# Edge aggregation by half-buckets of 63 nodes, with products in column halves of the array

## The chip, the cores and the metric

The program runs on one core of one Trainium2 chip. The metric is the device time of one execution in microseconds. Engines are named as in the profile: PE is TensorE (PEld its weight loads), DVE is VectorE, ACT is ScalarE, POOL is GpSimd, SP is SyncE.

## What is computed

Two layers of a graph transformer on 3125 nodes with 256 features. An edge list of 53,125 pairs (25,000 drawn pairs in both directions, and one loop on each node) is shared by both layers. Each layer adds a graph part, a mixing part and a feed-forward part. The change touches the graph parts:

```python
# layer 0: weighted sum of gathered rows, then a filter
XF = jnp.matmul(x, filters)
msgs = edge_weight[:, None] * XF[edge_col]
out = jax.ops.segment_sum(msgs, edge_row, num_segments=N_NODES)
...
# layer 1: an MLP on 8 edge attributes gives four weights wA..wD of 64
m0a = wA * es * sh0
m0b = wD * jnp.einsum('eud,ed->eu', ev, sh1) * INV_SQRT3
m1a = wB[:, :, None] * es[:, :, None] * sh1[:, None, :]
m1b = wC[:, :, None] * ev * sh0[:, :, None]
ns = jax.ops.segment_sum(mid_s, src, num_segments=N)
nv = jax.ops.segment_sum(mid_v, src, num_segments=N)
deg = jax.ops.segment_sum(jnp.ones((src.shape[0],), node_hiddens.dtype), src, num_segments=N)
os_ = ns @ w2_s * inv2 + sc_s
ov = jnp.einsum('nud,uv->nvd', nv, w2_v) * inv2 + sc_v
```

## The kernel before

The kernel is a row of stages, each a block with its own instruction list for each engine and a barrier between them. Nodes stand in 25 tiles of 125 rows. Times are those of the profiled execution.

**sort_and_first_norm (0 to 646 us).** Edges are put into 25 buckets of 125 source nodes. L346 marks the edges of each bucket, L452 counts them by matmul, a prefix scan (L361) and a rounding to pairs of tiles give each bucket its first tile. The rank loop takes three matmuls a bucket (L461 to L463) and two DVE operations (L384, L387) to give each edge its position. POOL then writes 416 groups of 128 edge records to HBM by indirect DMA (L310). A tile is 128 edges; `ST` = 464 is their number, padding included. `bucket_of` holds the bucket of each pair of tiles.

**first_edges (646 to 1281 us).** For each of the 464 tiles POOL gathers 128 rows of `z` (L555) into one of 16 slots. The row numbers come from two small rings that DVE refills each 8 tiles (L541). ACT scales the rows by the edge weight (L670). DVE builds the one-hots of four tiles at once (L711, 4x125 columns), and PE sums the rows of a tile onto 125 nodes (L794, 257 columns, the last for the degree); two tiles share a PSUM bank and accumulate. DVE then reads the bucket (`value_load`, L729) and adds 125x257 onto `acc` (L732), once for each pair of tiles. Beside this PE, ACT and DVE run the edge MLP of layer 1 in groups of four tiles (L762, L767, L774, L782, evacuated by L724), and store its weights.

**combine_first (1281 to 1335 us).** 25 node tiles: ACT copies, four transposes (L894), filter matmuls (L905, L908), norm. **Slices and mix (1335 to 2077 us)** follow.

**second_edges (2077 to 2773 us).** DVE clears `acc` (L1980), then for each pair of tiles: products of gathered rows and edge weights (L1998, L2001 twice), one value_load (L2009) and one add of 125x512 (L2012). ACT scales the one-hots by three edge components (L1970, three a tile). PE clears a bank with a zero matmul (L2045), then a tile takes one matmul of 256 columns (L2046) and three of 128 (L2050). POOL gathers with L555 again, from rings.

**second_nodes (2773 to 2850 us).** For each of the 25 node tiles: three scaled copies on ACT (L2112, L2114, L2116), four transposes (L2181), a copy out of PSUM (L2150), four matmuls of 64 columns (L2191) and an add (L2156). **Routing and experts** end the program.

In every stage an engine takes its instructions in the order in which they are written, and semaphores tie the engines. Each fp32 matmul stands in the trace as two records.

## Time and profile before

| | us |
|---|---|
| median of 3 runs | 3239.2 |
| lowest and highest | 3236.84, 3247.19 |
| the profiled execution | 3249.45 |
| its span | 3247.6 |
| sort_and_first_norm | 0 to 646 |
| first_edges | 646 to 1281 |
| second_edges | 2077 to 2773 |
| second_nodes | 2773 to 2850 |

Over the span PE is busy 72%, DVE 56%, POOL 47% and ACT 35%. These are means over stages whose limits differ, so the reader should take each stage apart. "Idle before" in a row is time in which the engine stood still before its operation, followed by what released it; "issue" means that nothing in the profile was waited for.

### The profile page before, as it was taken

The page shows a single profiled execution, that of the slowest core. Times are in us where ns is not written, and L with a number is a line of the kernel's source. Part 1 is how long each engine was busy: PE and PEld are TensorE (multiplying, and loading weights), DVE is VectorE, ACT ScalarE, POOL GpSimd, SP SyncE. Part 2 cuts the span into 40 slices and gives each one's busy share as a digit, 9 for nine tenths or more (in the row PEclk, how much of TensorE's full clock was granted, in tenths as well). Part 3 has the DMA queues.
Part 4 walks back from the last instruction along what each step waited for, and adds up shares of the span by engine and source line. Part 5 has one row for each costly group of instructions (what it writes and reads, how often), then busy time and mean ns, then how long its engine had stood idle before and what let it go on. Part 6 is the DMA issues. An engine that isn't in the chain of part 4 may idle for free. (4 is left out here: it accounts for less than half of the span.)

```text
span 3247.6 us, 47053 instructions
## 1 busy us (share of the span) xinstructions
PE 2340.3 (72%) x11969; PEld 1700.0 (52%) x11969; DVE 1810.6 (56%) x3449; ACT 1148.3 (35%) x3331; POOL 1517.3 (47%) x1540
## 2 busy tenths in 40 slices
PE   4430000089999998896787699799999999846997
PEld 1420000055555555675343488677777777844665
DVE  7610000055555554694699788687777777476332
ACT  0000000045555554241333100166666666521333
POOL 1877777667777774000000000177766666002554
PEclk6555555589999998897899899899999999558999
DMA  3100000056666666000111455466666667032333
GB/s 138 44 6 6 6 6 6 16 201 204 199 205 200 203 199 131 8 0 19 31 37 34 87 109 112 134 186 181 183 181 181 181 182 161 9 132 85 59 57 48
DMA packets 168627, 338.29 MB, mean 104 GB/s; under 512 B 40808, under 2 KB 103515, under 8 KB 168024
## 3 DMA queue, kind: packets, MB, share of 16 engines
q1 hardware_dynamic: 99928, 197.35, 19.7%
q0 software_dynamic: 68608, 139.81, 17.6%
q8 instruction: 47, 0.77, 0.1%
q14 instruction: 44, 0.36, 0.0%
HBM read 244.06 MB, written 92.96 MB: 104 GB/s over the span
## 5 line engine op out<-in xcount | busy, mean ns | idle before, releaser
L555 POOL DMA_INDIRECT e_g<-y_rows,e_idx x464 | 468.1, 1009 | 211.4 <-issue 125.3
L1970 ACT ACTIVATE e_ohs<-e_oh,rec 128x125 f32<-128x125 f32 x1392 | 454.1, 389 | 239.8 <-PE bank L2050 182.6
L555 POOL DMA_INDIRECT g<-z_rows,idx_ring x464 | 457.5, 986 | 158.3 <-issue 127.6
L310 POOL DMA_INDIRECT rec_sorted<-rec_ring,row_ring x416 | 422.9, 1017 | 134.8 <-issue 121.9
L2050 PEld LDWEIGHTS bank<-e_prod,e_ohs 128*125 128x125 f32 x2784 | 378.1, 188 | 26.3
L762 PE MATMUL bank<-ident,e_attr 128*32 128x128 f32 x116 | 33.8, 291 | 493.4 <-DVE e_w L705 471.8
L2050 PE MATMUL bank<-e_prod,e_ohs 128*125 128x128 f32 x2784 | 380.9, 273 | 0.0
L2046 PE MATMUL bank<-e_prod,e_oh 128*125 128x256 f32 x928 | 300.6, 406 | 0.0
L794 PE MATMUL bank<-g,oh 128*125 128x257 f32 x928 | 291.3, 416 | 5.1 <-ACT g L670 5.1
L762 PEld LDWEIGHTS bank<-ident,e_attr 128*32 128x32 f32 x116 | 11.2, 97 | 539.1 <-DVE e_w L705 472.6
L670 ACT ACTIVATE g<-g,rec 128x256 f32<-128x256 f32 x464 | 234.1, 505 | 105.5 <-DMA g<-z_rows,idx_ring 101.1
L732 DVE TENSOR_TENSOR acc<-acc,bank 125x257 f32 x232 | 98.2, 423 | 298.1 <-PE bank L794 286.4
L701 DVE TENSOR_TENSOR x<-x,z 125x6400 f32<-125x6400 f32 x1 | 6.8, 6826 | 450.5 <-PEq L168 450.5
L2001 DVE TENSOR_TENSOR e_prod<-e_w,e_g 128x384 f32<-128x384 f32 x464 | 239.9, 558 | 0.0
L1958 POOL MEMSET e_nil<- 1x512 bf16 x1 | 0.5, 514 | 511.7 <-POOLq L1360 511.7
L2012 DVE TENSOR_TENSOR acc<-acc,bank 125x512 f32 x232 | 159.6, 688 | 134.0 <-PE bank L2050 127.7
L794 PEld LDWEIGHTS bank<-g,oh 128*125 128x125 f32 x928 | 159.6, 192 | 100.4 <-issue 49.4
L650 ACT COPY e_attr<-rec 128x32 f32 (+1 forms) x116 | 23.7, 205 | 491.0 <-DMA rec<-rec_sorted 491.0
L1895 PE MATMUL bank<-mx_work,mx_bd 128*128 128x250 f32 (+1 forms) x832 | 176.1, 369 | 18.2 <-DVE mx_work L1740 18.2
L1895 PEld LDWEIGHTS bank<-mx_work,mx_bd 128*128 128x128 f32 x832 | 154.4, 192 | 36.3 <-DVE mx_work L1740 19.0
L782 PE MATMUL bank<-e_w,e_h 64*128 64x256 f32 x928 | 167.1, 438 | 0.0
L2046 PEld LDWEIGHTS bank<-e_prod,e_oh 128*125 128x125 f32 x928 | 137.3, 187 | 52.9 <-issue 52.9
(417 smaller groups left out, 4381.4 us busy)
## 6 DMA issues: line engine op xcount, KB each, us to landing
w_rows<-e_wout SPq DMA_DIRECT2D x116, 512.0 KB, 3.2
e_w<-w_rows SPq DMA_DIRECT2D x116, 512.0 KB, 3.8
mx_shf<-q_rows SPq DMA_DIRECT2D x192, 125.0 KB, 3.2
ex_w<-in_L_ffn_W SPq DMA_DIRECT2D x16, 512.0 KB, 10.2
rec<-rec_sorted SPq DMA_DIRECT2D x2, 3712.0 KB, 12.1
g<-z_rows,idx_ring POOLq DMA_INDIRECT x464, 3.6
e_g<-y_rows,e_idx POOLq DMA_INDIRECT x464, 3.9
rec_sorted<-rec_ring,row_ring POOLq DMA_INDIRECT x416, 2.1
```

The lines of the kernel that those rows point to most:

```text
L310: nc.gpsimd.indirect_dma_start(out=c.rec_dram, out_offset=bass.IndirectOffsetOnAxis(ap=row_ring[h][0:n, u:u + 1], axis=0), in_=rec_ring[h] ...
L555: nc.gpsimd.indirect_dma_start(out=slots[h * HALF + u], out_offset=None, in_=table, in_offset=bass.IndirectOffsetOnAxis(ap=idx_ring[h][:, ...
L670: nc.scalar.activation(g[:, u, 0:D], g[:, u, 0:D], ACT.Copy, scale=flat(rec, j)[:, R_W:R_W + 1]).then_inc(s_weighed, 1)
L732: v.tensor_tensor(flat(acc, b), flat(acc, b), bank[u // 2 % 2][0:NP_, 0:D + 1], ALU.add).then_inc(s_acc, 1)
L782: r = mm(bank[(2 if k % 2 == 0 else 6) + h][:, pair * 4 * MUL:(pair + 1) * 4 * MUL], h2[half, k % GR, pair * P:pair * P + P], w3[half, :], ...
L794: nc.tensor.matmul(bank[u // 2 % 2][0:NP_, 0:D + 1], oh[:, u % (2 * OG), :], g[:, u, :], start=u % 2 == 0, stop=u % 2 == 1).then_inc(s_mm, 1)
L1895: mm(bank[i % 2][:, 0:w], bd[:, half, s, :], work[:, i % 2, s * QC:s * QC + w], start=s == 0, stop=False)
L1970: r = nc.scalar.activation(ohs[:, u % 4, d, :], oh[:, u % (2 * OG), :], ACT.Copy, scale=flat(rec, j)[:, R_SH + 1 + d:R_SH + 2 + d])
L2001: r = v.tensor_tensor(to[:, t, 1:7, :].rearrange("p (b d) f -> p b d f", b=2), bcast(w[:, u + t, 1:3, :].unsqueeze(2), [P, 2, 3, MUL]), bc ...
L2012: v.tensor_tensor(flat(acc, b), flat(acc, b), bank[u // 2 % 8][0:NP_, :], ALU.add).then_inc(s_acc, 1)
L2046: mm(to[:, 0:4 * MUL], oh[:, u % (2 * OG), :], of[:, 0:4, :].rearrange("p b f -> p (b f)"), start=False, stop=False)
L2050: r = mm(to8[:, 4:6 + d:1 + d, :], ohs[:, u % 4, d, :], of[:, 4 + d:8:3 - d, :], start=False, stop=u % 2 == 1 and d == 2)
```

## The change

The 25 buckets become 50 half-buckets: of each node tile of 125 the first 63 and the last 62. Every tile now belongs to one half-bucket. `ST` stays 464. Consequences through the stages:

- The sort marks, counts and ranks 50 buckets. The count matmul gives 114 rows, so that the high and the low part of an offset stand on separate partitions and one matmul instead of two adds them. Edges of other buckets get a large negative number by the triangle matrix, and DVE takes one maximum from PSUM a bucket. ACT makes `pick_row` instead of DVE.
- One-hots are 64 wide. In first_edges a tile takes two products of 129 columns, one in PE columns 0 to 63 and one in 64 to 127; the add is 128x129 and has its own value_load, once a tile.
- Row numbers for the gathers are converted once into `dst_all`. POOL's gathers are unrolled and wait only for free slots, each eight tiles. Layer 1 uses the same list.
- combine_first is unrolled and transposes `acc` directly; ACT copies go, the degree is collected by matmul at the end.
- second_edges has no zero matmul; the low half takes 256 columns, the high half 128 and four times 64. The add is 128x256, once a tile, each with a value_load; eight banks serve eight tiles.
- second_nodes is unrolled. Sixteen 64x64 matmuls against the identity, on diagonal quarters of the array, take the place of the four transposes; the copy out of PSUM is split between DVE and ACT, and the scale by degree moves into the last add.

```diff
-SQ = (E + NT * (2 * P - 1)) // (2 * P)
-ST = 2 * SQ
+HB = 63
+MB = 64
+NK = 2 * NT
+KH2 = 64 + NK
+BIG = 65536.0
+ST = (E + NK * (P - 1)) // P
...
-            for b in range(NT):
+            for b in range(NK):
                 dve.wait_ge(s_rank, b + 1)
-                r = v.tensor_tensor(part[:, :], bank[b % 2][:, 0:ET], inb[:, b, :], ALU.mult)
-                r.then_inc(s_rank_used, 1)
                 dve.wait_ge(s_rank_used, b + 1)
-                link(v.tensor_tensor(pos[:, :], pos[:, :], part[:, :], ALU.add))
+                v.tensor_tensor(pos[:, :], pos[:, :], bank[b % 2][:, 0:ET], ALU.max).then_inc(s_rank_used, 1)
...
                 mm(bank[b % 2][:, 0:ET], ltri_b[:, :], inb[:, b, :], start=True, stop=False)
-                mm(bank[b % 2][:, 0:ET], pick_row[:, b, :], off_hi[:, :], start=False, stop=False)
-                mm(bank[b % 2][:, 0:ET], pick_row[:, b, :], off_lo[:, :], start=False, stop=True).then_inc(s_rank, 1)
+                mm(bank[b % 2][:, 0:ET], pick_row[0:KH2, b, :], off_hl[:, :], start=False, stop=True).then_inc(s_rank, 1)
...
-    with pool.Fori(1, ST // UN) as i:
-        half(i, 0, True)
-        half(i, 1, True)
+    for j in range(ST):
+        if j >= UN and j % HALF == 0:
+            pool.wait_ge(s_used, (j - HALF) // per)
+        nc.gpsimd.indirect_dma_start(
+            out=slots[j % UN], out_offset=None, in_=table,
+            in_offset=bass.IndirectOffsetOnAxis(ap=c.dst_all[:, j:j + 1], axis=0)).then_inc(s_got[j % UN], 16)
...
             def add(i, u):
-                q = i * (UN // 2) + u // 2
-                b = dve.value_load(c.bucket_of[0:1, bass.ds(q, 1)], min_val=0, max_val=NT)
-                dve.wait_ge(s_mm, q * 2 + 2)
-                dve.wait_ge(s_acc, q + 1)
-                v.tensor_tensor(flat(acc, b), flat(acc, b), bank[u // 2 % 2][0:NP_, 0:D + 1],
-                                ALU.add).then_inc(s_acc, 1)
+                j = i * UN + u
+                b = dve.value_load(c.bucket_of[0:1, bass.ds(j, 1)], min_val=0, max_val=NK)
+                dve.wait_ge(s_mm, j + 1)
+                dve.wait_ge(s_acc, j + 1)
+                v.tensor_tensor(flat(acc, b), flat(acc, b), bank[u % 2][:, 0:P + 1], ALU.add).then_inc(s_acc, 1)
...
-                nc.tensor.matmul(bank[u // 2 % 2][0:NP_, 0:D + 1], oh[:, u % (2 * OG), :], g[:, u, :],
-                                 start=u % 2 == 0, stop=u % 2 == 1).then_inc(s_mm, 1)
+                for side in range(2):
+                    at = slice(side * MB, (side + 1) * MB)
+                    r = mm(bank[u % 2][at, 0:P + 1], oh[:, u % (2 * OG), :], g[:, u, side * P:(side + 1) * P + 1],
+                           start=True, stop=True)
+                r.then_inc(s_mm, 1)
...
+                low, high, of = bank[u % 8][0:MB, :], bank[u % 8][MB:P, :], prod[:, u % 4, :, :]
+                pe.wait_ge(s_ohs, j + 1)
+                mm(low[:, 0:4 * MUL], oh[:, u % (2 * OG), :], of[:, 0:4, :].rearrange("p b f -> p (b f)"),
+                   start=True, stop=True)
+                mm(high[:, 0:2 * MUL].rearrange("p (b f) -> p b f", f=MUL), ohs[:, u % 4, 0, :], of[:, 4:8:3, :],
+                   start=True, stop=False)
+                for d in range(1, 3):
+                    mm(high[:, (1 + d) * MUL:(2 + d) * MUL], ohs[:, u % 4, d, :], of[:, 7, :], start=False, stop=False)
+                for d in range(1, 3):
+                    r = mm(high[:, 0:MUL], ohs[:, u % 4, d, :], of[:, 4 + d, :], start=False, stop=d == 2)
...
+                for h in range(2):
+                    for k in range(4):
+                        for side in range(2):
+                            at = slice(side * MB, (side + 1) * MB)
+                            r = nc.tensor.matmul(bank[2 * (t % 2) + h][at, k * MB:(k + 1) * MB],
+                                                 acc[at, 2 * t + h, k * MUL:(k + 1) * MUL], c.ident[at, at],
+                                                 start=True, stop=True)
```

What stands in DVE's queue in first_edges, for a group of four tiles, before. `bucket_of` is the table of buckets, `bank` a PSUM bank, `e_wout` the edge weights to be stored; the two ISA rows belong to the value_load, the third carries the waits of the add:

```order
L711 TENSOR_TENSOR oh<-iota,rec 128x500
L729 TENSOR_LOAD bucket_of
L729 ISA x2
L732 ISA [waits s_e0_acc,s_e0_mm]
L732 TENSOR_TENSOR acc<-acc,bank 125x257
L724 TENSOR_TENSOR e_wout<-bank,rec 128x2x256 [waits e0_s_wt]
L724 TENSOR_TENSOR e_wout<-bank,rec 128x2x256
L729 TENSOR_LOAD bucket_of
L729 ISA x2
L732 ISA [waits s_e0_acc,s_e0_mm]
L732 TENSOR_TENSOR acc<-acc,bank 125x257
```

And after, from the one-hots to the load for the third of the four adds:

```order
L712 TENSOR_TENSOR oh<-iota,rec 128x256
L730 TENSOR_LOAD bucket_of
L730 ISA x2
L733 ISA [waits s_e0_acc,s_e0_mm]
L733 TENSOR_TENSOR acc<-acc,bank 128x129
L730 TENSOR_LOAD bucket_of
L730 ISA x2
L733 ISA [waits s_e0_acc,s_e0_mm]
L733 TENSOR_TENSOR acc<-acc,bank 128x129
L725 TENSOR_TENSOR e_wout<-bank,rec 128x2x256 [waits e0_s_wt]
L730 TENSOR_LOAD bucket_of
L730 ISA x2
```

A group had two value_loads and two adds; now it has four of each, and two evacuations still stand between them.

PE's queue in second_nodes, one node tile and the next, before (`sn_rows` are the scaled rows, `sn_cols` their transposes):

```order
L2181 MATMUL bank<-ident,sn_rows 128x125 [waits sl_s_in,sl_s_fold]
L2181 MATMUL bank<-ident,sn_rows 128x125 x3
L2191 MATMUL bank<-sn_w,sn_cols 125x64 [waits sl_s_in]
L2191 MATMUL bank<-sn_w,sn_cols 125x64 x3
L2181 MATMUL bank<-ident,sn_rows 128x125 [waits sl_s_in,sl_s_fold]
L2181 MATMUL bank<-ident,sn_rows 128x125 x3
```

And after:

```order
L2180 MATMUL bank<-ident,acc 64x64 [waits cf_s_add,cf_s_mm]
L2180 MATMUL bank<-ident,acc 64x64 x15
L2195 MATMUL bank<-sn_w,sn_cols 125x64 [waits cf_s_add,cf_s_mm]
L2195 MATMUL bank<-sn_w,sn_cols 125x64 x3
L2180 MATMUL bank<-ident,acc 64x64 [waits cf_s_add,cf_s_mm]
L2180 MATMUL bank<-ident,acc 64x64 x15
```

Four transposes of 125 columns became sixteen products of 64 columns; the four matmuls with the weights stay.

## Rows read from the trace of the kernel before

**Rows 1.** Windows by stage: us, busy us of each engine, granted clock, DMA share, GB/s.

```profile
33.00:66.00 33.00, 32.43 (x77) 5.75 (x77) 30.44 (x54) 0.00 (x0) 0.00 (x0) 0.50 0.39 154
664.00:1262.00 598.00, 558.24 (x2626) 342.23 (x2626) 308.59 (x624) 319.56 (x912) 455.42 (x463) 0.97 0.64 198
1281.00:1335.00 54.00, 46.38 (x300) 42.70 (x300) 38.78 (x104) 19.00 (x53) 0.14 (x1) 0.91 0.02 5
2091.00:2756.00 665.00, 628.07 (x3860) 515.64 (x3860) 523.24 (x1083) 448.14 (x1374) 467.23 (x464) 0.99 0.62 180
2781.00:2846.00 65.00, 63.43 (x300) 61.54 (x300) 27.29 (x50) 41.55 (x171) 0.00 (x0) 0.50 0.00 0
```

**Rows 2.** Line L555: ns min/median/max, first and last start; then by window.

```profile
L555 POOL DMA_INDIRECT g<-z_rows,idx_ring x464: 947/953/1408, 662.1 to 1261.5; - x155
L555 POOL DMA_INDIRECT e_g<-y_rows,e_idx x464: 948/957/1422, 2091.7 to 2755.9; - x155
...
L555 POOL DMA_INDIRECT g<-z_rows,idx_ring x463 | 456.2, 985 | 142.9 <-issue 127.6 <-DVE idx_ring L541 8.8 <-PE bank L794 6.5
L555 POOL DMA_INDIRECT e_g<-y_rows,e_idx x464 | 468.1, 1009 | 211.4 <-issue 125.3 <-DVE e_idx L541 85.1 <-DVE e_prod L2001 0.9
```

**Rows 3.** Timeline of DVE in first_edges: start, us, operation, idle before it.

```profile
909.02 0.67 DVE L711 TENSOR_TENSOR oh<-iota,rec 128x500 f32<-128x500 f32 x1
910.05 0.42 DVE L732 TENSOR_TENSOR acc<-acc,bank 125x257 f32 x1 [0.36 <-PE bank L794]
```

**Rows 4.** The ends of both edge stages: windows, ACT's timeline, last adds.

```profile
1240.00:1260.00 20.00, 15.35 (x64) 8.94 (x63) 7.13 (x15) 7.65 (x22) 14.91 (x16) 0.91 0.97 120
...
1269.76 0.51 ACT L670 ACTIVATE g<-g,rec 128x256 f32<-128x256 f32 x1 [1.22 <-DMA g<-z_rows,idx_ring]
1278.02 0.51 ACT L670 ACTIVATE g<-g,rec 128x256 f32<-128x256 f32 x1 [1.92 <-DMA g<-z_rows,idx_ring]
...
1279.94 0.42 DVE L732 TENSOR_TENSOR acc<-acc,bank 125x257 f32 x1 [3.34 <-PE bank L794]
...
2772.29 0.69 DVE L2012 TENSOR_TENSOR acc<-acc,bank 125x512 f32 x1 [2.18 <-PE bank L2050]
```

**Rows 5.** The start of second_edges, timeline of POOL and of DVE.

```profile
2091.72 0.96 POOL L555 DMA_INDIRECT e_g<-y_rows,e_idx  x1 [14.31 <-DVE e_idx L541]
2092.98 0.96 POOL L555 DMA_INDIRECT e_g<-y_rows,e_idx  x1 [0.30 <-issue]
...
2079.74 11.15 DVE L1980 MEMSET acc<- 125x13312 f32 x1 [3.11 <-issue]
...
2095.78 0.43 DVE L1998 TENSOR_TENSOR e_prod<-e_w,e_g 128x256 f32<-128x256 f32 x1 [4.29 <-DMA e_g<-y_rows,e_idx]
```

**Rows 6.** Timeline of DVE in second_edges, then its queue's load of one bucket number.

```profile
2307.82 0.42 DVE L1998 TENSOR_TENSOR e_prod<-e_w,e_g 128x256 f32<-128x256 f32 x1
2308.15 1.02 DVE L2001 TENSOR_TENSOR e_prod<-e_w,e_g 128x384 f32<-128x384 f32 x2
2309.12 0.69 DVE L2012 TENSOR_TENSOR acc<-acc,bank 125x512 f32 x1
2309.72 0.42 DVE L1998 TENSOR_TENSOR e_prod<-e_w,e_g 128x256 f32<-128x256 f32 x1
...
L2009 DVEq TENSOR_LOAD <-bucket_of x1: 303/303/303, 2309.5 to 2309.5; - x1
```

**Rows 7.** Timeline of PE in second_edges, and in mix (four column groups of 32).

```profile
2303.72 0.70 PE L2046 MATMUL bank<-e_prod,e_oh 128*125 128x256 f32 x2
2304.26 0.82 PE L2050 MATMUL bank<-e_prod,e_ohs 128*125 128x128 f32 x6
...
L1843 PE MATMUL bank<-mx_ke,mx_kv x16: 315/315/315, 1595.8 to 1596.2; 125*32 125x65 f32 x16
```

**Rows 8.** The sort: the count matmuls, and DVE's operations in the rank loop.

```profile
L452 PE MATMUL bank<-inb,pick x25: 339/339/554, 16.0 to 22.1; 128*25 128x416 bf16 x25
...
L384 DVE TENSOR_TENSOR part<-bank,inb 128x416 f32<-128x416 f32 x25 | 14.8, 592 | 1.6 <-PE bank L463 0.6
```

More of the change, by code:

```diff
@@ L324, in _ @@
         def _(act):
+            act.wait_ge(s_const, 3)
+            for lo in (0, 64):
+                half = slice(lo, lo + 64)
+                nc.scalar.copy(pick_row[half, :, :], bcast(c.ident[half, lo:lo + NK].unsqueeze(2), [64, NK, P])) \
+                    .then_inc(s_pick, 1)
             act.wait_ge(s_var, 1)
@@ L889, in _ @@
         def _(pe):
[L890 to L900 removed]
+            mm = nc.tensor.matmul
@@ L918, in slice_weights @@
+            for h in range(2):
+                r = mm(bank[6][0:NP_, 0:NT], place[MB:P, h, :], acc[MB:P, h:NK + h:2, P], start=h == 0, stop=h == 1)
+            r.then_inc(s_deg, 1)
 def slice_weights(c, swt, tokens):
@@ L1911, in second_edges @@
     nc, bank = c.nc, c.bank
-    HALF = UN // 2
     OG = 4
```

414 lines of the change are left out of this document (196 added, 218 removed).

## The prediction

> **What bounds the kernel now.** I read the windows by stage first. In both edge stages PE, DVE and POOL all look loaded, so busy shares do not settle it [rows 1]. The gathers do: in first_edges 464 of them start between 662.1 and 1261.5, one each 1.295 us, of which 0.985 is work and most of the rest a step of 0.30 that waits for nothing; only some 15 us of the stage are waits for DVE or PE [rows 2, 5]. POOL bounds first_edges. In second_edges the gathers start each 1.435 us. The same two terms make 1.009 + 0.30 = 1.31; the rest is waiting, 85.1 us, for DVE to write row numbers into a ring [rows 2]. DVE does so behind adds that wait for PE, which is busy 628 of 665 us at 2.4 GHz (granted clock 0.99) [rows 1]. So there a loop over three engines, with PE as its fullest, sets the pace. second_nodes is PE at 1.2 GHz (granted 0.50), busy 63.4 of 65 us [rows 1].
>
> Both edge stages have a tail. The seeded edges fill 446 of 464 tiles; the last 18 gather 128 copies of row 0, and DMA goes to a share of 0.97 in the window where that begins [rows 4]. ACT's scaling of these tiles comes four tiles in 8.25 us, 2.07 each [rows 4]. Counting the same edges into half-buckets gives 443 tiles, so 21 are in the tail after.
>
> **The sort.** The count doubles to 50 matmuls. Before, they took 6.1 us for 25 [rows 8]: which fits the two lengths in the row: eleven at about 0.35 and fourteen at 0.175. 50 of them take 11 x 0.35 + 39 x 0.175 = 10.7, so +4.5; the DVE cast of 3.5 us ahead of them goes to ACT, and 1.2 us of new small DVE operations come in: +2.2 in sum. Bound: 50 x 0.35 would be +9. In the rank loop two DVE operations of 592 ns in a chain, 1.257 a bucket, become one chained operation for each of twice as many buckets; PE runs two matmuls of 416 columns, 0.69 at 1.2 GHz [rows 1, 8]. So 50 x 0.60 to 50 x 0.70 against 31.4: -1.4 to +3.6, I take +2. Wider bucket tables add 0.5. The sort: **+4.7**, all ahead of the first scatter. The scatters themselves are unchanged in number and kind.
>
> **first_edges.** POOL stays the bound. Without pressure a gather is 0.953 + 0.30 = 1.257 [rows 2, 5]; the mean of 0.985 comes from single long ones, which I expect to be rarer as DVE's one-hot operation halves. I take 1.275 (bounds 1.257 and 1.295). To the end of the full tiles: 662.1 + 443 x 1.275 = 1226.9, against 662.1 + 446 x 1.295 = 1239.5. From there to the last add it was 40.4 us; three more tail tiles at 2.07 make 46.6. End 1273.5 against 1279.9 [rows 4]: **-6.4**.
>
> What could be late next is DVE's queue. A value_load and its add cost the queue 1.03 us, read off the start of the one-hots to that of the add behind it [rows 3]. Four of these, two evacuations of which half is hidden behind the next load, and the one-hots' dispatch are about 4.8 us for four tiles, 1.20 a tile: just under 1.275. PE's load falls or stays: its two products of 129 columns stream together as many columns as one of 257, so if the halves overlap a tile gains 0.2 us, and if not it loses nothing.
>
> **combine_first.** Four transposes stay four, and PE, busy 46 of 54 us, bounds it [rows 1]; a shorter start gives **-0.5**. Slices, mix and the end: nothing.
>
> **second_edges, the start.** The first gather waited 14.3 us, behind the clearing of `acc` for 11.15 us [rows 5]. Now it waits for nothing: some 14 us earlier. But products still wait for the clearing, and gather 16 needs the slot of tile 0, freed with seven others. The first products come when clearing and one-hots end, about 2091.5 instead of 2095.8; eight tiles later, near 2101.5, POOL goes on. Its line becomes 2101.5 + (j - 16) x 1.31, or 2080.5 + 1.31 j.
>
> **second_edges, the pace.** POOL's is 1.31, the terms of before without the wait for a ring. DVE must be under it. In the rows the bucket's load starts at 2309.5, before the products queued ahead of it start at 2309.72, so it is hidden there; the products take 1.30 (2307.82 to 2309.12) [rows 6]. The second add waits for the first to be complete: 0.6 behind it (the self-wait; between 0.42 and 1.03). The add itself, 256 columns, holds the engine 0.35. So a pair is 1.30 + 0.6 + 0.4 = 2.3, or 2.65 with one-hots of 0.35: 1.24 a tile, 1.27 with loop steps. Close, but below. ACT has 0.389 x 3 a tile for 125 columns, fewer now. PE: a pass of 128 columns takes 0.109 (six in 0.65), 256 columns 0.215 [rows 7]. The high half is 128 + 4 x 64 = 384 columns, twice, 0.65; the low half, 0.43, runs beside it if the halves overlap, and the sum is 1.08 if not. Both are under 1.31 at 2.4 GHz. At 1.2 GHz they are 1.3 and 2.2. The end of the full tiles is 2080.5 + 443 x 1.31 = 2660.8 against 2091.7 + 446 x 1.435 = 2731.7; the tail was 40.6 and becomes 46.8: last add 2707.6 against 2772.3. **-64.7**. Bounds: 1.29 a tile (-74) and 1.43 (-8).
>
> Do the halves overlap? In mix 16 products of 65 columns start within 0.4 us [rows 7]; one by one, at half the time of a 128-column pass, they would take 0.88 even at 2.4 GHz. They use four groups of 32 PE columns and the same rows, as the halves do. The Trainium skill ("TensorE: Matmul & The Clock Gate", Part 3, The mechanism) says that a weight load overlaps matmuls in flight only when it goes to other rows. By that each load of this change would be exposed; the trace disagrees, since the six passes of L2050, with six loads onto the same rows, take 0.82 in all. What it would cost is rival F.
>
> **second_nodes.** Before, 12 records a tile of 0.211 each (63.43 / 300), 2.54 us [rows 1]. The eight of L2191 stay: 1.69. The four transposes give way to 32 records of 64 columns; at 1.2 GHz one is 0.109 (half the columns of a 128-column pass at half the clock), and with two quarters of the array working side by side 16 x 0.109 = 1.74. With 0.15 for changes between shapes a tile is 3.6. 25 x (3.6 - 2.54) = +26.5; the first transposes now run during the wait for weights, -1.5. **+25** (bounds +20, and +68 if the quarters do not overlap).
>
> **Sum.** +4.7 - 6.4 - 0.5 - 64.7 + 25 = -41.9. Span 3247.6 - 41.9 = 3205.7. The profiled execution was 3249.45 with that span, 10 above the median of 3239.2; moved by the same amount the median gives **3197**.
>
> **Rivals.**
>
> A. *DVE's queue becomes the bound in first_edges.* If the evacuations hide nothing, four tiles cost 4 x 1.03 + 2 x 0.60 = 5.3, 1.33 a tile, +24 on the sum: about 3221. For it: DVE's slack is 6%, and PE may run only two banks ahead. Against: 16 slots smooth the jitter. Chance 0.15.
>
> B. *The queue's load is not hidden in second_edges either* (the slower end). If the second add comes 1.03 behind the first and the next products wait too, a pair is 1.30 + 1.03 + 0.35 and half a one-hot, 2.85, or 1.43 a tile. Then second_edges gains only some 4 us of its start, and with A the sum is +4.7 + 18 - 0.5 - 4 + 25 = +43: 3282. It decides from about 0.9 us between two adds of a pair. Against it stands the load that began before the products did [rows 6]. Chance 0.05.
>
> C. *The nodes' stage warms up.* If the clock were granted in full, PE would need half, 1.8, and the copies and adds would set about 2.0 a tile: 25 x (2.0 - 2.54) = -13.5 instead of +26.5. Sum -82: 3157. For it: the change puts real products where transposes stood. The Trainium skill (the same page, Part 4: PE-mode transpose) says that transpose mode does not count as busy in the same way for the clock. Against: combine_first also has four transposes a tile and a granted clock of 0.91; and eight of twelve records before were plain matmuls, at 0.50 throughout [rows 1]. Chance 0.14.
>
> D. *The clock falls in the edge stages.* PE will be in use about half of the time in second_edges instead of 94%, and it did fall at the end of first_edges, to 0.91 in that window [rows 4]. If it falls and the halves overlap, 1.3 a tile from PE joins POOL's 1.31 and the pace is some 1.36: +22, 3219. If it falls and they do not, PE needs 2.2 a tile and it ends far above 3300. Against: the full PE that this makes would bring the clock back. Chances 0.08 and 0.03.
>
> E. *The change does not do what it says for PE* (halves one after the other, 2.4 GHz): 1.08 a tile is hidden by POOL in second_edges, and only the quarters in second_nodes show it: +43, 3240, no change. Chance 0.06.
>
> F. *Weight loads are exposed*, since both halves load the rows that the other streams through. A load of 125 columns is busy 0.134 (515.64 / 3860) [rows 1], one of 64 about half, 0.067: twelve a tile make 0.8, and PE needs 0.65 + 0.8 to 1.08 + 0.8. At 1.7 second_edges ends 119 us later than before, and first_edges' PE goes to some 1.5 a tile, +97: about 3480. The rows of L2050 speak against it. Chance 0.02.
>
> **How the numbers follow.** The forecast has 0.47, A 0.15, C 0.14, D 0.08 + 0.03, E 0.06, B 0.05, F 0.02. Range: 3155, just below C, to 3237, below E; outside lie E, B, F and the heavy D, 0.16, and the edges of the others. The forecast's own bounds come from the paces: 1.257 in first_edges and 1.29 in second_edges give 3180, 1.295 and 1.34 give 3219. About 0.3% (10 us) is what a measurement of this kernel can tell from no change. Faster by more: forecast, A, C and the light D, 0.84. Within: E, 0.06. Slower: B, F and the heavy D, 0.10.
>
> **What would show it.** First gather to last in first_edges over 463: 1.27 to 1.28 right, 1.33 means A. Second_edges 1.31, with no waits of L555 for DVE; two adds of a pair 0.6 apart, or 1.03 for B. Granted clock near 1.0 in both. The two products of one tile in first_edges starting a few ns apart. second_nodes at 0.50 and 3.6 us a tile, or near 2.0 for C. The scatters starting 4.7 us later. The prediction is wrong if DVE's idle time in the edge stages is gone, or if PE's clock is not that of before.

## The result: half a per cent or less, where 1.3 was forecast

| | before | changed |
|---|---|---|
| median of 7 runs each, one chip | 3241.5 us | 3228.0 us |
| lowest and highest | 3236.8, 3247.2 | 3210.6, 3231.0 |
| profiled execution, span | 3249.5, 3247.6 | 3228.0, 3226.2 |

The ratio is 0.995 with a 95% interval of 0.993 to 0.997: faster by 13 us, where 42 were forecast (3197). On two further chips the same pair gave 1.002 (0.999 to 1.004) and 1.001 (0.999 to 1.003). So the change gains half a per cent on one chip and nothing on two. The profile of before that the forecast started from was 8 us above the median of its kernel, so the two profiles stand 21.4 us apart where the medians stand 13.5 apart. Of the 28 us between forecast and measurement, 20.5 lie in the stages below and 8 in that starting point. One execution below, 3256.5 us of the run with bf16 products ahead of second_nodes, was in a slower state: it is in that run's median of 3210.6 us, which is 3203.8 without it, but in no ratio.

Where the 21.4 us between the two profiles lie, read from starts of the same operations in both:

| stretch | before | changed | difference | forecast |
|---|---|---|---|---|
| start to first gather of first_edges | 662.1 | 664.2 | +2.1 | +4.7 |
| first gather to last add of first_edges | 617.8 | 623.0 | +5.2 | -6.4 |
| on to the clearing of `acc` in second_edges | 799.8 | 799.6 | -0.2 | -0.5 |
| clearing to last add of second_edges | 692.6 | 633.3 | -59.3 | -64.7 |
| on to the last add of second_nodes | 74.0 | 101.5 | +27.5 | +25 |
| on to the end | 401.3 | 404.6 | +3.3 | 0 |

The largest miss is first_edges, 11.6 us. The windows of the changed kernel, to be held against [rows 1] (us, busy us of PE, PEld, DVE, ACT and POOL, granted clock, DMA share, GB/s):

```profile
664.00:1240.00 576.00, 502.68 (x3382) 271.35 (x3382) 305.39 (x759) 304.72 (x878) 423.13 (x443) 0.94 0.61 199
2110.00:2650.00 540.00, 331.24 (x4920) 304.05 (x4920) 455.79 (x1129) 316.84 (x1232) 416.27 (x407) 0.99 0.65 199
2731.00:2821.00 90.00, 90.00 (x939) 84.51 (x937) 21.71 (x48) 25.36 (x120) 0.00 (x0) 0.50 0.01 1
```

In second_edges PE is no longer the fullest engine: 331 of 540 us against 628 of 665. In first_edges PE has more slack too, but its clock is 0.94. The gathers, against [rows 2] (first by line, then what the engine waited for before them in both stages together):

```profile
L564 POOL DMA_INDIRECT g<-z_rows,dst_all x464: 947/953/1273, 664.2 to 1266.4; - x155
L564 POOL DMA_INDIRECT e_g<-y_rows,dst_all x464: 949/978/1579, 2084.6 to 2702.2; - x155
...
  PE bank L787: 27.4, 31
  DVE dst_all L708: 14.9, 1
  DVE e_prod L2012: 3.4, 3
```

In first_edges the pace is (1266.4 - 664.2) / 463 = 1.301 us, a little slower than before, although the mean gather did get shorter:

```profile
L564 POOL DMA_INDIRECT g<-z_rows,dst_all x443 | 423.9, 957 | 167.5 <-issue 125.3 <-PE bank L787 27.4 <-DVE dst_all L708 14.9
L564 POOL DMA_INDIRECT e_g<-y_rows,dst_all x407 | 417.5, 1026 | 124.0 <-issue 123.4 <-DVE e_prod L2012 0.6
```

0.957 + 0.30 is 1.257, the floor that the prediction named, times 463 is 582 us. The gathers took 602: 443 us of work, 132 us of steps of 0.30, and 27.4 us in which POOL waited for PE to free a slot. The steps are fewer than the gathers, as a wait takes the place of one. Of the 27.4 us, 18.2 lie in eight waits of more than 1 us, and in the 10 us ahead of each of these the granted clock was between 0.58 and 0.86. The other 23 waits, 9.2 us, are shorter. This is the worst place, first as windows:

```profile
820.00:840.00 20.00, 17.71 (x120) 9.70 (x119) 10.90 (x28) 10.29 (x31) 13.92 (x15) 0.91 0.60 199
840.00:860.00 20.00, 19.47 (x89) 10.21 (x86) 8.80 (x22) 7.19 (x21) 13.06 (x15) 0.57 0.57 190
```

And the two longest waits of POOL, in its timeline (start, us, operation, idle before it):

```profile
852.14 0.95 POOL L564 DMA_INDIRECT g<-z_rows,dst_all  x1 [2.98 <-PE bank L787]
...
865.30 0.95 POOL L564 DMA_INDIRECT g<-z_rows,dst_all  x1 [3.32 <-PE bank L787]
```

The clock falls to 0.57, PE is busy all the time and does less (89 records in 20 us, not 120), and the next two groups of gathers come 3 us late. PE's timeline at the lower clock, one group of four tiles from one transpose of the edge attributes (L755) to the next (granted clock 0.50 from 846 to 854):

```profile
846.75 0.39 PE L755 MATMUL bank<-ident,e_attr 128*32 128x128 f32 x1
847.08 1.23 PE L775 MATMUL bank<-e_w,e_h 64*128 64x256 f32 x4
...
854.00 0.40 PE L755 MATMUL bank<-ident,e_attr 128*32 128x128 f32 x1
```

7.25 us for four tiles, 1.81 a tile against POOL's 1.257. How well the stage makes up for it at 2.4 GHz is what the experiments ask.

What went as forecast: the two halves of a product do run side by side. PE in second_edges, the low half (L2048) and the high half (L2050) of one tile start 10 ns apart, and six products take 0.51 us (2298.60 to 2299.11):

```profile
2298.60 0.42 PE L2048 MATMUL bank<-e_prod,e_oh 128*64 128x256 f32 x1 [1.75 <-DVE e_prod L2012]
2298.61 0.43 PE L2050 MATMUL bank<-e_prod,e_ohs 128*64 128x128 f32 x2
...
2299.11 0.43 PE L2048 MATMUL bank<-e_prod,e_oh 128*64 128x256 f32 x1
```

The second add of a pair comes 0.63 behind the first, not 1.03, against [rows 6]:

```profile
2300.78 0.41 DVE L2023 TENSOR_TENSOR acc<-acc,bank 128x256 f32 x1
2301.41 0.42 DVE L2023 TENSOR_TENSOR acc<-acc,bank 128x256 f32 x1 [0.21 <-DVE acc L2023]
```

And the nodes' stage, PE's timeline: 1.90 for the sixteen products (two records each), 1.87 for the four behind, 3.77 us a tile where 3.6 was forecast, all at clock 0.50. The 24 tiles from 2731.1 to 2821.0 keep that pace.

```profile
2751.88 1.97 PE L2180 MATMUL bank<-ident,acc 64*64 64x64 f32 x32
2753.78 1.94 PE L2195 MATMUL bank<-sn_w,sn_cols 128*125 128x64 f32 x8
2755.65 1.97 PE L2180 MATMUL bank<-ident,acc 64*64 64x64 f32 x32
```

### The profile page after: what moved, and what is told of

It reads as the page before. It is cut to its first block and busy times, and to the rows that moved or that the text cites. A ratio compares the mean times of both kernels' runs of the same rounds, so it can differ in the third digit from the quotient of the medians.

```text
span 3226.2 us, 56361 instructions
## 1 busy us (share of the span) xinstructions
PE 2076.8 (64%) x15275; PEld 1495.1 (46%) x15275; DVE 1798.4 (56%) x3851; ACT 1037.8 (32%) x3259; POOL 1510.3 (47%) x1543
## 5 line engine op out<-in xcount | busy, mean ns | idle before, releaser
L564 POOL DMA_INDIRECT e_g<-y_rows,dst_all x464 | 475.2, 1024 | 655.5 <-POOLq L1377 511.9
L564 POOL DMA_INDIRECT g<-z_rows,dst_all x464 | 444.1, 957 | 173.9 <-issue 131.7
L1981 ACT ACTIVATE e_ohs<-e_oh,rec 128x64 f32<-128x64 f32 x1392 | 359.0, 335 | 276.1 <-PE bank L2055 133.5
L2048 PE MATMUL bank<-e_prod,e_oh 128*64 128x256 f32 x928 | 280.5, 418 | 253.8 <-DVE e_prod L2012 228.5
L755 PE MATMUL bank<-ident,e_attr 128*32 128x128 f32 x116 | 34.4, 296 | 476.9 <-DVE e_w L705 470.1
L733 DVE TENSOR_TENSOR acc<-acc,bank 128x129 f32 x464 | 134.4, 290 | 285.3 <-PE bank L787 221.9
L787 PE MATMUL bank<-g,oh 128*64 128x129 f32 x1856 | 212.8, 310 | 74.2 <-DVE acc L733 58.3
L755 PEld LDWEIGHTS bank<-ident,e_attr 128*32 128x32 f32 x116 | 11.1, 96 | 501.3 <-DVE e_w L705 470.8
L2023 DVE TENSOR_TENSOR acc<-acc,bank 128x256 f32 x464 | 193.3, 417 | 61.1 <-DVE acc L2023 59.3
L2048 PEld LDWEIGHTS bank<-e_prod,e_oh 128*64 128x64 f32 x928 | 91.2, 138 | 285.2 <-ACT e_ohs L1981 246.5
L2050 PE MATMUL bank<-e_prod,e_ohs 128*64 128x128 f32 x928 | 195.6, 294 | 0.0
L2055 PE MATMUL bank<-e_prod,e_ohs 128*64 128x64 f32 x1856 | 190.1, 227 | 0.0
L2053 PE MATMUL bank<-e_prod,e_ohs 128*64 128x64 f32 x1856 | 189.0, 226 | 0.0
L2053 PEld LDWEIGHTS bank<-e_prod,e_ohs 128*64 128x64 f32 x1856 | 175.4, 142 | 0.0
## 6 DMA issues: line engine op xcount, KB each, us to landing
rec<-rec_sorted SPq DMA_DIRECT2D x2, 3712.0 KB, 12.1
```

What stands on the lines that cost most here:

```text
L564: nc.gpsimd.indirect_dma_start(out=slots[j % UN], out_offset=None, in_=table, in_offset=bass.IndirectOffsetOnAxis(ap=c.dst_all[:, j:j + 1] ...
L787: r = mm(bank[u % 2][at, 0:P + 1], oh[:, u % (2 * OG), :], g[:, u, side * P:(side + 1) * P + 1], start=True, stop=True)
L1981: r = nc.scalar.activation(ohs[:, u % 4, d, :], oh[:, u % (2 * OG), :], ACT.Copy, scale=flat(rec, j)[:, R_SH + 1 + d:R_SH + 2 + d])
L2023: v.tensor_tensor(flat(acc, b), flat(acc, b), bank[u % 8][:, 0:4 * MUL], ALU.add).then_inc(s_acc, 1)
L2048: mm(low[:, 0:4 * MUL], oh[:, u % (2 * OG), :], of[:, 0:4, :].rearrange("p b f -> p (b f)"), start=True, stop=True)
L2050: mm(high[:, 0:2 * MUL].rearrange("p (b f) -> p b f", f=MUL), ohs[:, u % 4, 0, :], of[:, 4:8:3, :], start=True, stop=False)
```

## Experiments

Two theories for first_edges. **Clock:** PE's granted clock falls in places, it is then slower than the gathers, and POOL stops for lack of slots. **Queue:** DVE's value_load ahead of each add delays the freeing of PE's two banks, so that the stage has little speed in reserve. For second_edges and second_nodes the runs test where the gain came from and what the loss was. Ratios are to the kernel before on the same chip; runs were made on five chips beside that of the result. The columns are read from one profile of each kernel: granted clock from 664 to 1240, us of POOL's waits for slots, and us from the first gather to the last. An entry marked with * leaves out part of the computation.

| first_edges of | ratio, 95% interval | clock 664 to 1240 | waits for PE's slots | first to last gather |
|---|---|---|---|---|
| before (first profile) | 1 | 0.98 | 6.5 | 599.4 |
| changed, first chip | 0.995 (0.993 to 0.997) | 0.94 | 27.4 | 602.2 |
| changed, second chip | 1.002 (0.999 to 1.004) | 0.88 | 47.1 | 623.4 |
| changed, third chip | 1.001 (0.999 to 1.003) | 0.91 | 46.4 | 623.8 |
| changed, in three runs with edits in other stages | | 0.93, 0.95, 0.95 | 28.2, 25.1, 22.8 | 608.0, 602.7, 599.9 |
| doubled products | 0.995 (0.993 to 0.998) | 0.99 | 29.8 | 599.9 |
| doubled products, in two runs with edits in second_nodes | | 0.98, 0.99 | 29.7, 26.8 | 599.7, 597.3 |
| no value_loads * | 0.987 (0.984 to 0.990) | 0.92 | 12.0 | 588.9 |
| no value_loads, doubled * | one run | 0.98 | 3.3 | 585.5 |
| paired loads | 1.007 (1.005 to 1.010) | 0.82 | 80.1 | 651.7 |
| paired loads, with full transposes in second_nodes | | 0.88 | 43.8 | 618.9 |
| paired loads, doubled | 0.994 (0.993 to 0.996) | 0.98 | 11.3 | 588.6 |
| paired loads, doubled, with full transposes | | 0.98 | 14.7 | 590.8 |

**The changed kernel again, on two more chips.** No edit.

> The changed kernel once more, beside the others of this call. Expected 3228 us, within 0.3%. Its profile is read for what varies from run to run: if the pauses of the gathers in first_edges (27 us in the profile read so far) come from PE's clock, their place and number change with the places where the granted clock falls, and the time with them; if DVE's queue sets the pace there, first_edges takes the same time in every profile.

> The changed kernel as the reference on this chip, since its ratio to the kernel before was 0.995 on one chip and 1.002 on another. Clock theory: its waits for slots in first_edges and its granted clock there (27 us at 0.94, 47 us at 0.88 so far) move together again, and the ratio lies between 0.995 and 1.003.

Measured: 3252.2 and 3253.4 us, ratios 1.002 and 1.001, so the expected 3228 was missed by 24 us. The waits are not the same in every profile, as they would be if DVE's queue set the pace: 27, 47 and 46 us at a clock of 0.94, 0.88 and 0.91. What grows are the waits of more than 1 us, from 18.2 to 40.6 and 37.9 us; the granted clock in the 10 us ahead of each of them was again 0.58 to 0.86. The short ones make 6.5 and 8.5 us, as before. The longest of the second profile, at a granted clock of 0.50 from 848 to 858, and its sum over the stage (us, times, longest):

```profile
858.27 0.95 POOL L564 DMA_INDIRECT g<-z_rows,dst_all  x1 [4.98 <-PE bank L787]
...
POOL g L564 <- PE bank L787: 47.1, 27, 5.0
```

Over whole executions the mean granted clock was 0.823 to 0.830 in the seven on the first chip and 0.811 to 0.825 in the twenty on the other two, where the kernel before had 0.835 to 0.845. The chip alone does not fix it: on the second chip, the same first_edges took 608.0 us at 0.93 in the run with bf16 products ahead of second_nodes. Why one execution has more falls than another was not found. The other stages hold: in the second chip's profile the clearing to the last add of second_edges takes 634.8 us, against 633.3. The third profile shows the waits where the clock is low; windows of 60 us:

```profile
844.00:904.00 60.00, 51.01 (x364) 27.54 (x363) 32.76 (x82) 32.40 (x94) 45.54 (x48) 1.00 0.64 205
904.00:964.00 60.00, 50.61 (x358) 27.20 (x356) 33.24 (x83) 32.05 (x93) 44.74 (x47) 1.00 0.63 201
...
1144.00:1204.00 60.00, 54.44 (x304) 29.25 (x304) 28.35 (x70) 27.31 (x80) 37.59 (x40) 0.75 0.56 180
1204.00:1264.00 60.00, 54.94 (x324) 29.38 (x320) 28.89 (x72) 28.72 (x84) 39.79 (x42) 0.79 0.55 176
```

In the last two, 40 and 42 gathers are made instead of 47 or 48.

**Only the list of row numbers.** The kernel before, with the unrolled gathers of the change (and the buffers of mix that share memory, to make room):

```diff
-        pool.wait_ge(s_ring, i * 2 + h + 1)
-        pool.sem_inc(c.s_pass, 1)
-        for u in range(HALF):
+    for j in range(ST):
+        if j >= UN and j % HALF == 0:
+            pool.wait_ge(s_used, (j - HALF) // per)
...
-                if u == 0:
-                    indices(c, idx_ring, rec, i, 1, s_ring)
```

> The kernel before, with only the gathers changed: one list of row numbers, unrolled, no ring and no wait for it. Buckets, one-hots and products stay those of before. Theory (a loop with PE as its fullest engine bounded second_edges before): only the earlier start helps, some 4 us there and at most 5 in first_edges, 3232 to 3238. Rival (the 85 us that POOL waited for ring entries was the bound): second_edges' gathers go to 1.31 a tile and the time falls by about 55 us, to 3186.

Measured: 3229.9 us, 0.994 (0.991 to 0.996), on the chip where the changed kernel gave 1.002. The 85.1 us of waits for a ring entry became waits for slots:

```profile
POOL e_g L547 <- DVE e_prod L1980: 80.6, 56, 5.5
```

So the theory of the prediction holds, the ring was not the bound: the gathers' pace stays 1.43 ((2729.9 - 2068.3) / 463). The time, 3229.9, is below the expected 3232 to 3238, and second_edges gained 16.0 us (clearing to last add 676.6 against 692.6), not 4. The copies into the ring are 58 DVE operations of 0.17 us between an add and the next products, some 10 us, and they are gone; that they would stand in the loop of DVE and PE, and not beside it, I had not priced. It is the likeliest part of the other 12, argued from their number and length. One small part of the change, by itself, does at least as well as the whole of it.

**PE kept fuller in first_edges.** In every second tile both products are issued twice, the second time with the same result in the same place:

```diff
-                for side in range(2):
+                for side in (0, 1, 0, 1)[0 if u % 2 else 2:]:
```

> The changed kernel; in first_edges the two products of every second tile are issued twice onto the same sums, which adds 0.22 us of PE work for two tiles and changes nothing else. Clock theory: the granted clock of 664 to 1240 rises from 0.94 to near 0.99, POOL's waits for slots fall from 27 us to a few, and the time falls by 10 to 20 us, to about 3212. Queue theory (DVE's value_loads): PE is no limit, the waits stay, 3228. If PE's work itself is the limit: slower, 3235 or more.

Measured: 3231.4 us, 0.995, where the changed kernel had 1.002 on the same chip: 21 us less. About 3212 was expected, and a few us of waits. The clock is 0.99 as expected, the long waits are gone, but 29.8 us of short ones are there:

```profile
POOL g L564 <- PE bank L787: 29.8, 45, 1.2
```

So the clock is the cause of the long waits. The doubled products have a price, though: the waits of at most 1 us were 6.5 to 9.2 us in the three profiles without them. Against profiles of the same stage at 0.94 or 0.95 (599.9, 602.2 and 602.7 us) nothing is gained; against those at 0.88 and 0.91 it is some 24 us. Whether the products themselves make the short waits, or the slack that DVE's queue leaves them, is asked next.

**No value_loads.** Each add of both edge stages goes to the first half-bucket, which takes away the load and, with it, the address from a register:

```diff
-                b = dve.value_load(c.bucket_of[0:1, bass.ds(j, 1)], min_val=0, max_val=NK)
...
-                v.tensor_tensor(flat(acc, b), flat(acc, b), bank
+                v.tensor_tensor(acc[:, 0, :], acc[:, 0, :], bank
```

> The changed kernel with no value_load in either edge stage: each add goes to the first half-bucket, so the sums of the other half-buckets are left out; the adds, waits and products are all there. Queue theory (a value_load for each tile keeps DVE late, and PE waits for it with only two banks): first_edges' gathers run at 1.26 a tile with next to no waits for slots, some 15 to 20 us less in that stage, and second_edges gains some 5. Clock theory: PE's waits for DVE go, but the granted clock still falls in places and POOL still waits 20 to 45 us for slots; the stage moves by less than 8 us.

> No value_loads in either edge stage (all sums onto the first half-bucket, the others are left out) and the doubled products of every second tile in first_edges. Without the loads alone POOL still waited 12 us for slots at a granted clock of 0.92. If that rest is the clock's, it goes with the clock at 0.99: waits of 0 to 3 us, gathers from first to last in 583 us (1.258 each). If PE's work is the rest, it stays or grows beyond 12.

Measured: 3198.0 us, 0.987. The clock still falls (0.92), but the waits are 12 us, between the two theories: with a short DVE queue the stage loses less to a fall. PE's waits for DVE, 58.3 us in the first profile of the changed kernel, are gone. With the doubled products as well, the waits are 3.3 us and the gathers take 585.5 us, close to the 583 expected; so the doubled products cost next to nothing where the queue is short. That is the stage without either cause. In second_edges the pace is 1.305 and 1.300, from 1.334, and the stage takes 14 us less, where 5 were expected: the loads cost there as well, and through the gathers, whose mean falls (below).

**Paired loads.** DVE reads two bucket numbers ahead of two adds:

```diff
+                if u % 2 == 0:
+                    for t in range(2):
+                        held[t] = dve.value_load(c.bucket_of[0:1, bass.ds(j + t, 1)], min_val=0, max_val=NK)
+                b = held[u % 2]
```

> The changed kernel; in first_edges DVE loads the bucket numbers of two tiles before the first of their adds, so each second add follows its product without a load between. Same number of loads. If the loads' place (latency between PE's product and the add that frees its bank) is what costs in first_edges, POOL's waits for slots fall from 25 to 47 us to under 15, and the kernel gains 10 to 20 against the changed one. If their sheer number costs (DVE's queue is full), nothing changes.

> Paired loads and doubled products in first_edges. Paired loads alone lost 80 us to waits for slots at a granted clock of 0.82. Clock theory: with the clock held up by the doubled products (0.98 or more) these waits fall below 30 us and the kernel comes to 0.990 to 0.995 of before. If the pairing itself (PE held up by a late first add) is what lost the time, the waits stay above 60 us at whatever clock.

Alone this was worse than the kernel before by 0.7%, against both expectations: 3270.0 us, the waits 80.1 us and the clock 0.82. The same first_edges in another run on that chip, with full transposes in second_nodes, had 43.8 us at 0.88, and the changed first_edges there 22.8 us at 0.95 (one execution). With the clock held up by the doubled products the same pairing is the best version of the stage that leaves nothing out, 11.3 us of waits and 588.6 us, 14.7 and 590.8 in a second run. 40 us of each, first the pairs alone, then with doubled products:

```profile
800.00:840.00 40.00, 37.32 (x198) 19.70 (x197) 18.09 (x47) 17.41 (x50) 24.94 (x27) 0.70 0.51 169
```

```profile
800.00:840.00 40.00, 37.83 (x312) 22.02 (x308) 21.55 (x56) 21.96 (x64) 30.45 (x32) 1.00 0.64 209
```

With DVE's queue unchanged, the waits go from 80.1 and 43.8 us to 11.3 and 14.7 when the clock is held up. The runs with and without doubled products were made on different chips. Why the pairing lets the clock fall more often was not found.

**The gathers in second_edges.** The products of 384 columns read one operand instead of two, so six of eight blocks lack the edge weight:

```diff
-                    r = v.tensor_tensor(to[:, t, 1:7, :].rearrange("p (b d) f -> p b d f", b=2),
-                                        bcast(w[:, u + t, 1:3, :].unsqueeze(2), [P, 2, 3, MUL]),
+                    r = v.tensor_scalar(to[:, t, 1:7, :].rearrange("p (b d) f -> p b d f", b=2),
```

> The changed kernel; in second_edges the two products of 384 columns read one operand (the gathered rows, times 1) instead of two, so the edge weights are left out of six of eight blocks. If the long gathers come from DVE operations that read two operands from SBUF, the mean gather goes from 1.02 to about 0.96 us and the 130 gathers over 1 us to under 40; the pace goes from 1.334 to 1.26 to 1.28. If they come from DMA traffic or from the queue's loads, the mean stays at 1.02.

Measured, one run, 3212.2 us; the pace is (2686.2 - 2083.5) / 463 = 1.302. The mean gather, as here and in the run without value_loads:

```profile
L564 POOL DMA_INDIRECT e_g<-y_rows,dst_all x418 | 414.7, 992 | 127.4 <-issue 127.1 <-DVE e_prod L2012 0.3
```

```profile
L564 POOL DMA_INDIRECT e_g<-y_rows,dst_all x416 | 414.3, 996 | 126.8 <-issue 125.3 <-DVE e_prod L2011 1.5
```

0.992 and 0.996 against 1.026: each takes off some 0.03 of the 0.07 above the floor of 0.953. The expectation named one cause and the mean should have fallen to 0.96, the pace to 1.26 to 1.28; it is not the only one. The edit also made these products of DVE shorter, 0.365 us each for 0.551, so the operand is not separated from DVE's time. That time by itself is not the cause: from 2110 to 2650 DVE was busy 456 us in the changed kernel, 400 in this run, but 473 without value_loads, where the gathers are as short. What DVE and POOL share there stays open.

**Keeping PE busy ahead of second_nodes.**

```diff
+            pe.wait_ge(s_busy, 1)
+            for _ in range(26):
+                nc.tensor.matmul(bank[7][:, :], busy[:, 0:P], busy[:, :], start=True, stop=True)
             pe.wait_ge(s_dn, 2)
```

> The changed kernel; in second_nodes PE runs 26 bf16 products of 512 columns, whose result is not used, during the wait for the weights, so that the stage's loop begins at 2.4 GHz. Theory A: the clock holds through the loop once it is up; a node tile takes 2.0 us in place of 3.6, and the time is 3190. Theory B: it falls back within a few tiles, and 3.6 a tile and 3228 stay. The first tile alone will show what the loop costs at the higher clock.

Measured: 3210.6 us, 0.988 (0.984 to 0.992), against 1.002 for the changed kernel on that chip; 3190 was expected, from 3228. 5.8 us of unused products, during a wait, and the clock is up through the whole loop, 2.1 us a tile:

```profile
2738.00:2790.00 52.00, 51.18 (x968) 47.87 (x968) 22.43 (x51) 22.72 (x120) 0.00 (x0) 1.00 0.01 3
```

The stage takes 60.8 us from the last edge add to the last node add, from 101.5. That is Theory A.

**The same for the kernel before** (with the list):

> The kernel before with the list of row numbers, and in second_nodes 34 bf16 products of 512 columns while the weights are waited for. If the clock holds there too, a node tile goes from 2.54 to about 1.5 us, bound by ACT's three scaled copies (0.40 + 0.44 + 0.44 less their overlap, and the squares), and the time is 3230 - 20 to 25 on the earlier chip: 3207. If transposes let the clock fall again where products did not, it stays at 3230.

Measured: 3206.8 us, 0.989 (0.986 to 0.992); the list alone had 0.994 on another chip. The expected time came, but not for the reason given, as the stage itself takes 71.5 us, against 71.8 with the list alone. Where the rest of the difference comes from was not looked for. The stage began at the full clock and lost it:

```profile
2752.00:2758.00 6.00, 4.03 (x33) 3.46 (x33) 2.88 (x5) 4.86 (x20) 0.00 (x0) 1.00 0.00 0
2758.00:2764.00 6.00, 5.90 (x35) 5.77 (x32) 2.88 (x5) 4.44 (x19) 0.00 (x0) 0.59 0.01 3
2764.00:2815.00 51.00, 50.51 (x238) 48.79 (x237) 21.73 (x40) 31.78 (x134) 0.00 (x0) 0.50 0.00 0
```

At the full clock PE waited for ACT's scaled copies (4.03 of 6 us busy), and then the clock fell. With the list alone the same tiles, begun at 0.50, came up by themselves for a time and fell again:

```profile
2762.00:2770.00 8.00, 8.00 (x41) 8.00 (x41) 3.75 (x7) 5.72 (x27) 0.00 (x0) 0.50 0.00 0
2780.00:2790.00 10.00, 8.31 (x54) 7.90 (x54) 4.61 (x9) 7.75 (x34) 0.00 (x0) 0.78 0.00 0
2790.00:2800.00 10.00, 9.84 (x48) 9.46 (x48) 4.40 (x8) 6.23 (x27) 0.00 (x0) 0.50 0.00 0
```

So the products of the change kept a clock that the tiles of before did not keep, and, as their own profile shows, did not raise it. Whether the idle third or the form of the products let it fall was not separated.

**Full transposes in second_nodes.** Four transposes of 128x128 take both halves at once, and four products with block-diagonal weights take their result:

```diff
-                    for k in range(4):
-                        for side in range(2):
-                            at = slice(side * MB, (side + 1) * MB)
-                            r = nc.tensor.matmul(bank[2 * (t % 2) + h][at, k * MB:(k + 1) * MB],
+                    for kk in range(2):
+                        r = nc.tensor.transpose(bank[2 * (t % 2) + h][:, kk * P:(kk + 1) * P],
+                                                acc[:, 2 * t + h, kk * P:(kk + 1) * P], c.ident[:, :])
```

> The changed kernel; in second_nodes four full 128x128 transposes of both halves at once take the place of the sixteen 64x64 products, and four products with block-diagonal weights of 128x128 that of the four with 64 columns. If PE at 1.2 GHz bounds the stage by columns and loads, as the rows say, a node tile goes from 3.6 to 4 x 0.21 + 8 x 0.21 = 2.55 us and the kernel gains 25 us against the changed one of the same chip. If the wait for copies between the two halves bounds it, less than 10.

Measured: 3176.6 us, 0.980 (0.976 to 0.984). The changed kernel was not run on that chip; the stage takes 49.7 us from last edge add to last node add, from 101.5, so it gains 52 where 25 were expected. The first tile is at the lower clock and takes 2.6 us (transposes at 2732.16, the next at 2734.77), as expected; then the clock rises with nothing added for it, and a tile takes 1.39:

```profile
2734.00:2768.00 34.00, 33.79 (x289) 33.00 (x288) 20.24 (x47) 22.24 (x118) 0.00 (x0) 0.96 0.01 2
```

**Combinations.**

> The changed kernel with both additions: doubled products in every second tile of first_edges, and the bf16 products in second_nodes. If the two gains are independent, they add: 20 us from the first and 40 from the second against the changed kernel on the same chip, about 0.982 of the kernel before.

> Full transposes in second_nodes (3176.6 on the earlier chip, 0.980 of before) with the paired loads in first_edges. If the paired loads help as hoped, 0.975 of before, 3160 to 3170; otherwise 0.980.

> Full transposes in second_nodes and doubled products in first_edges. Clock theory: the doubled products again take 10 to 20 us off against the full transposes alone, whose ratio was 0.980: 0.975, 3160 to 3170. If the doubled products only helped on one chip by chance: 0.980.

> All three together: full transposes in second_nodes, doubled products and paired loads in first_edges. With the clock held up, paired loads cut the waits for slots from about 28 to 11 us; if that gain adds to the full transposes' 0.977, the ratio is 0.972 to 0.974, about 3160. If the two interact, 0.977.

Doubled products and the bf16 products: 3181.7 us, 0.985 (0.977 to 0.992); 0.982 was expected. Full transposes with paired loads alone: 3204.4 us, 0.990 (0.987 to 0.993), where 0.975 or 0.980 was expected, at a clock of 0.88 in first_edges. Full transposes with doubled products: 3177.4 us, 0.977 (0.975 to 0.978), where 0.975 was expected; that the doubled products add something to the transposes' 0.980 (0.976 to 0.984) does not stand out of the intervals. All three: 3176.2 us, 0.977 (0.976 to 0.979), not the 0.972 to 0.974 hoped for. Its first_edges did as expected (14.7 us of waits, 590.8 us of gathers, 7 less than without the pairs), but the gathers of second_edges took 1.356 each ((2700.3 - 2072.5) / 463), against 1.344 without the pairs, and the two cancel. In all four profiles with paired loads the mean gather of second_edges is 1.037 to 1.046 us, in the eight with single loads and no edit in that stage 1.023 to 1.034, though second_edges is the same; this was not explained. The last two kernels beat the kernel before by more than 2%.

A deeper ring of sums in first_edges wasn't tried; so the part of the two banks in the waits is argued only from PE's waits for DVE (58.3 us in the first profile of the changed kernel, none named in either run without value_loads).

## The prediction, step by step

**The sort, +4.7.** +4.0 at the first scatter (73.85 against 69.8), +2.1 at the first gather. Two terms were off inside: the count ended 0.3 us later, not 2.2, and a rank step takes 0.69 us (50 from 35.0 to 69.1), the upper of the two bounds, since an operation of 0.587 is followed by its own wait.

**first_edges, -6.4: wrong, +5.2, and some 20 us more on two other chips.** The step that failed is "POOL stays the bound. I take 1.275", with bounds of 1.257 and 1.295. Over the full tiles the pace was 1.302 ((1241.1 - 664.2) / 443), which makes 12.1 us; the tail came as forecast, 46.1 us for 46.6. The term for the gather was good, 0.957 + 0.30 is even below it. What the sum put at nothing is POOL's waits for PE, 27.4 us. What the text used against trouble was that 16 slots smooth the jitter (rival A), and that PE's load "falls or stays". It looked at PE at 2.4 GHz alone. Rival D named the clock, but asked what it costs in second_edges and gave it 0.08; in first_edges, where a group takes 7.25 us at 1.2 GHz against POOL's 5.03, it costs most. Its counter-argument, that a full PE brings the clock back, was borne out (0.57 from 840 to 860, 0.92 from 860 to 880) and does not help: by then gathers have stood still for 3 us and more at a time (2.98 and 3.32 above, 5.0 at most in the second profile). Rival A was right in part of its mechanism, DVE's queue with 6% of slack, though not in the form of a steady 1.33: the queue sets how much a fall costs, as the waits are 23 to 47 us with falls and the long queue, 12 with falls and the short one. With next to no falls they are 27 to 30 with the long queue and doubled products, and 3 with the short queue and doubled products. So the falls alone explain the long waits, and the queue what each of them, or any work added to PE, costs. The long queue at full clock without doubled products was never had over a whole stage.

**second_edges, -64.7: right in mechanism, 5 too high.** The line of the start was good: gather 16 was given for 2101.5 and came at 2108.2 with the stage itself 7 us later. The term mis-sized is the pace of 1.31, a sum of 0.30 and the mean gather of before, 1.009. From gather 16 to the end of the full tiles it was 1.330 ((2676.3 - 2108.2) / 427), as the mean gather rose to 1.026 in the steady part; that is 8 to 9 us, and a tail 3 us shorter than forecast (43.8 for 46.8) took part of it back. The run with the list alone puts about 16 of the 59 us down to the list; the other 43 are left for PE's lighter work, that is for the half-buckets, by subtraction, as no run has half-buckets with a ring.

**second_nodes, +25: right, +27.5.** Both halves of the array at work, clock at 0.50; 3.77 us a tile, 0.17 above the forecast. The sentence from the Trainium skill ("TensorE: Matmul & The Clock Gate", Part 4: PE-mode transpose), that transposes do not count as busy for the clock in the same way, stood for rival C. C did not come: without transposes the clock stayed down. And with four full transposes in each tile, beside eight records of products, it came up by itself (0.96 from 2734 to 2768). So here transposes are not what decides. What the Trainium skill says of weight loads (the same page, Part 3, The mechanism) stood for rival F. F did not come either, and the trace does not agree with the rule: six products, twelve records with their loads, in 0.51 us.

**The end, 0.** +3.3 in unchanged code. It was 402.4 to 408.9 us in the fourteen other profiles of the changed kernel and its variants, and 401.3 to 401.9 in the three of the kernel before and its variants, so it may belong to the change rather than to the spread; its cause was not looked for.

**B and E** did not occur: adds of a pair 0.63 apart, halves side by side.

**The range and the chances.** 3228 lies in the range, but on its upper side, and the sign was given 0.84. As the two further chips show, "the same" had far more than 0.06. The forecast took one profile, 8 us above its median, and read the clock of a stage from it as if it were a property of the stage. For a stage whose PE gets emptier, that was the assumption to doubt.

## What to carry to other kernels

A change that takes work off PE can take its clock as well: before counting on the slack, work out what the stage costs at 1.2 GHz with a row of the same kernel at that clock, and if that is above the pace of the producer, give it a rival of its own, priced in the same stage. Unused products can hold the clock up: 26 ahead of a loop, in a wait, took 41 us off that stage. Two more in every second tile took 21 us off on a chip where the clock had been 0.88, but made short waits of their own and gave nothing against executions at 0.94 or 0.95. Run the changed kernel on more than one chip before explaining 10 us. Try the small parts of a large change alone: the list of row numbers, some ten lines, gave as much as the whole, and what the half-buckets gained was taken back by a stage that with four full transposes becomes faster than before.

## What was not expected of the hardware

- A loop of small fp32 products can hold either clock: the same 25 tiles ran at 0.50 throughout or at 1.00 throughout, 3.77 or 2.1 us a tile, according to whether PE had run bf16 products of 512 columns just before. At 0.50 PE was busy all of 90 us and the clock did not rise.
- The same first_edges had a granted clock of 0.88 to 0.95 in six profiles, and 599.9 to 623.8 us of gathers. Medians of the changed kernel were 3228, 3252 and 3253 us on three chips; the kernel before moved by 11.
- POOL's gathers, which are issues of a DMA, depend on what DVE does, though not simply on how long it is busy: 0.953 us in the median of first_edges, 1.026 in the mean of second_edges; 0.996 without DVE's loads of a register, 0.992 with products of one operand, which are also shorter.
